# A graph layer's edge sum: weighted fp32 one-hots replaced by split fp32r messages, taken in four slots per block

## The diff under test

ScalarE first writes each gathered row times its edge weight, rounded to fp32r (`msg_h`, two groups deep). VectorE writes over the ring what is left, row times weight minus that high part, also fp32r, and builds for a whole group of four tiles one-hots without weights in one instruction. TensorE multiplies each one-hot with the high part and then with the remainder, both in fp32r. A ring place is given back per group, after TensorE's second product. Each block's groups are dealt out to four slots (group boundaries 0, n/4, n/2, 3n/4, n, rounded down), and a chunk has 16 slots: up to three per expert, from expert 0 to the second slot of expert 5. The sums alternate between PSUM banks 6 and 7. Blocks beyond the 49 real ones no longer get a group. The row numbers are stored as bytes, the gather indices are decoded in place, and the ring stays at 16 tiles.

```diff
+SLOTS = 4
+SLOT_AT = [(e, w) for e in range(EXP) for w in range(3) if (e, w) != (0, 2)][:CT * SLOTS]
-        select = sb("select", [P, GT, P])
+        select = sb("select", [P, GT, P], F32R)
+        msg_h = sb("msg_h", [P, 2 * GT, D], F32R)
-        ring = sb("ring", [P, RING, D])
+        ring = sb("ring", [P, RING, D], F32R)
# GpSimd, gathers
-                            pool.wait_ge(tiles_used, r * RING + j + SUB - RING + GT)
+                            pool.wait_ge(groups_used, r * (RING // GT) + (j // GT + 1 - RING // GT + 2))
# ScalarE
+            def messages(i, k, s_):
+                n_ = (i * CT + k) * SLOTS + s_
+                a, z = (act.value_load(slot_i[0:1, bass.ds(n_ + q, 1)], min_val=0, max_val=MAX_GROUPS) for q in (0, 1))
+                with act.Fori(a, z) as q:
+                    act.wait_ge(rows_ready, (q + 1) * GT)
+                    act.wait_ge(groups_used, q + 1)
+                    act.sem_inc(msg_go, 1)
+                    for t in range(GT):
+                        ins = nc.scalar.activation(msg_h[:, bass.ds((q % 2) * GT + t, 1), :],
+                                                   ring[:, bass.ds((q % (RING // GT)) * GT + t, 1), :].bitcast(F32), ACT.Copy,
+                                                   scale=recs[:, bass.ds(q, 1), 1, t])
+                    ins.then_inc(high_msgs, 1)
                 for e in range(EXP):
+                    if slot:
+                        slot(e, 0)
                     if e + 1 < EXP:
                         relu(i, 0, e + 1, w)
...
+                    if slot:
+                        slot(e, 1)
...
                     relu(i, 1, e, w)
+                    if slot:
+                        slot(e, 2)
# TensorE
-            def block_sum(i, k):
+            def block_sum(i, k, s_):
...
                 with pe.Fori(a, z) as q:
+                    pe.wait_ge(low_msgs, q + 1)
                     for t in range(GT):
-                        if t == 0:
-                            pe.wait_ge(rows_ready, (q + 1) * GT)
-                        pe.wait_ge(select_ready, q * GT + t + 1)
-                        mm(ps[:, 6, 0:D], select[:, t, :], ring[:, bass.ds((q % (RING // GT)) * GT + t, 1), :],
-                           start=False, stop=False).then_inc(tiles_used, 1)
+                        mm(sums, select[:, t, :], msg_h[:, bass.ds((q % 2) * GT + t, 1), :], start=False, stop=False)
+                        ins = mm(sums, select[:, t, :], ring[:, bass.ds((q % (RING // GT)) * GT + t, 1), :], start=False, stop=False)
+                    ins.then_inc(groups_used, 1)
                 for e in range(EXP):
                     if e + 1 < EXP:
                         first(i, e + 1, w)
-                    if between and e in BLOCK_AT:
-                        between(BLOCK_AT.index(e))
+                    if slot:
+                        slot(e, 0)
...
                     second(i, e, w)
+                    if slot:
+                        slot(e, 1)
...
                         third(i, e - 1, nt)
+                    if slot:
+                        slot(e, 2)
# VectorE
-            step_on(V.tensor_scalar(groups_f[:, :], groups_f[:, :], 1.0, None, ALU.max))
+            step_on(V.tensor_scalar(groups_f[:, 0:TILES], groups_f[:, 0:TILES], float(SLOTS), None, ALU.max))
-            def block(i, k, b, stored):
...
-                        V.tensor_scalar(select[:, t, :], iota[:, :], row_of[:, bass.ds(q * GT + t, 1)],
-                                        recs[:, bass.ds(q, 1), 1, t], ALU.is_equal, ALU.mult).then_inc(select_ready, 1)
+            def messages(i, k, s_):
...
                 with v.Fori(a, z) as q:
+                    v.wait_ge(high_msgs, q + 1)
+                    v.sem_inc(dve_go, 1)
                     for t in range(GT):
+                        rows_ = ring[:, bass.ds((q % (RING // GT)) * GT + t, 1), :]
+                        V.scalar_tensor_tensor(out=rows_, in0=rows_.bitcast(F32), scalar=recs[:, bass.ds(q, 1), 1, t],
+                                               in1=msg_h[:, bass.ds((q % 2) * GT + t, 1), :].bitcast(F32),
+                                               op0=ALU.mult, op1=ALU.subtract)
+                    v.wait_ge(groups_used, q + 2)
+                    V.tensor_tensor(select[:, :, :], iota[:, :].unsqueeze(1).to_broadcast([P, GT, P]),
+                                    row_of[:, bass.ds(q * GT, GT)].unsqueeze(2).to_broadcast([P, GT, P]),
+                                    ALU.is_equal).then_inc(low_msgs, 1)
```

More of the change, by code:

```diff
@@ L65 @@
 HEAD_T = 4 * RING
+MID_T = TT // 2 // RING * RING
 TQ = TT // UNIT
@@ L161, in build @@
             w1_s, w2_s = mb("w1_s", [P, KF, HID]), mb("w2_s", [P, HM, D])
+            bo_row, b2_row = mb("bo_row", [1, D]), mb("b2_row", [1, D])
+            head_mask = mb("head_mask", [P, P])
             bdq = mb("bdq", [P, P])
@@ L234, in build @@
         gathered = [sem(f"gathered{q}") for q in range(RING // SUB)]
-        rows_ready, tiles_used, select_ready = sem("rows_ready"), sem("tiles_used"), sem("select_ready")
+        rows_ready, groups_used, high_msgs, low_msgs, msg_go = (
+            sem(n) for n in ("rows_ready", "groups_used", "high_msgs", "low_msgs", "msg_go"))
         params, diag_zero, mix_done, ew_loaded, bn_ready = (
@@ L285, in ahead, with ahead_blocks, slot_of @@
             last(FULL, 0, FULL // 2)
+        def ahead_blocks(eng, first, step, last):
+            first()
+            with eng.Fori(0, FULL // 2 - 1) as it:
+                for b in (0, 1):
+                    step(it * 2 + b, b, it)
+            for i in (FULL - 2, FULL - 1):
+                step(i, i % 2, i // 2)
+            last(FULL, 0, FULL // 2)
+        def slot_of(i, e, w):
+            n = SLOT_AT.index((e, w)) if (e, w) in SLOT_AT else CT * SLOTS
+            k, s_ = n // SLOTS, n % SLOTS
+            return (k, s_) if k < (TAIL_T if isinstance(i, int) and i == FULL else CT) else None
         block = ctx.enter_context(nc.Block())
@@ L352, in gather_round @@
                         if not first:
-                            pool.wait_ge(tiles_used, r * RING + j + SUB - RING + GT)
+                            pool.wait_ge(groups_used, r * (RING // GT) + (j // GT + 1 - RING // GT + 2))
                         pool.sem_inc(pool_go, 1)
                     pool.indirect_dma_start(
-                        ring[:, j, :], None, xn_rows,
+                        ring[:, j, :].bitcast(F32), None, xn_rows,
                         bass.IndirectOffsetOnAxis(ap=gather_idx[:, half, j % HALF:j % HALF + 1], axis=0),
@@ L407, in _ @@
             for half in (0, 1):
-                sp.dma_start(gather_idx[:, half, :], idx[:, half * HALF:(half + 1) * HALF]).then_inc(idx_staged[half], 16)
+                sp.dma_start(gather_idx[:, half, :].rearrange("p (t u) -> p t u", u=UNIT),
+                             rec_idx[:, half * HALF // UNIT:(half + 1) * HALF // UNIT, 0, :]).then_inc(idx_staged[half], 16)
             sp.wait_ge(idx_ready, 2)
@@ L416, in _ @@
                         half = q * SUB // HALF
-                        sp.dma_start(gather_idx[:, half, :],
-                                     idx[:, bass.ds((r + 1) * RING + half * HALF, HALF)]).then_inc(idx_staged[half], 16)
+                        sp.dma_start(gather_idx[:, half, :].rearrange("p (t u) -> p t u", u=UNIT),
+                                     rec_idx[:, bass.ds((r + 1) * (RING // UNIT) + half * (HALF // UNIT), HALF // UNIT), 0, :]
+                                     ).then_inc(idx_staged[half], 16)
             for half in (0, 1):
@@ L647, in _ @@
             act.wait_ge(ew_loaded, 16 * LOADS)
-            for c in range(0, EW, 2):
-                nc.scalar.activation(ew_h[:, c:c + 2, :], ew_l[:, c:c + 2, :], ACT.Copy).then_inc(ew_high, 1)
+            def messages(i, k, s_):
[10 more added lines that the diff above has]
+                    ins.then_inc(high_msgs, 1)
             def c_sqrt(i):
@@ L678, in relu, with experts @@
                           scale=bn_s[:, k, c:c + 1], bias=bn_t[:, k, c:c + 1])
-            def experts(i, b, nt, between=None, next_input=None):
+            def experts(i, b, nt, slot=None, between=None, next_input=None):
                 w = max(nt * P, MIN_W)
                 for e in range(EXP):
+                    if slot:
+                        slot(e, 0)
                     if e + 1 < EXP:
@@ L687, in experts @@
                         nc.scalar.activation(wT[:, 0:nt * P], ps[0:EXP, 7, 0:nt * P], ACT.Copy).then_inc(wT_ready, 1)
-                    if e == BLOCK_AT[-1] and between:
+                    if slot:
+                        slot(e, 1)
+                    if e == SLOT_AT[-1][0] + 1 and between:
                         between()
@@ L692, in experts @@
                     relu(i, 1, e, w)
+                    if slot:
+                        slot(e, 2)
             def c_first():
+                for k in range(CT):
```

(108 more changed lines are left out.)

16 lines of the change are left out of this document (6 added, 10 removed).

## The program it belongs to

```python
xn = _layernorm(x, axis=-1)
gnn = segment_sum(edge_weight[:, None] * xn[dst], src, num_segments=6250)   # the edge sum
x = x + gnn + mix(xn)                # linear attention and MLP
z = _layernorm(x, axis=-1)
w = softmax(mean(z, axis=0) @ Wr + br)       # z has a batch of one: a share per row and expert
h = relu(bn1(z @ W1[e] + b1[e]))
h = relu(bn2(h @ W2[e] + b2[e]))
x = x + sum_e w[:, e] * (h @ Wo[e] + bo[e])
```

## Baseline

| what | before |
|---|---|
| median of 3 runs (lowest to highest) | 2675.25 us (2665.8 to 2676.35) |
| the profiled execution: its own time, its span | 2671.39 us, 2669.6 us |
| mean granted TensorE clock, share of full speed | 0.953 |
| busy: PE, PEld, DVE, ACT, POOL | 2170.8, 1630.7, 1369.6, 1042.4, 1369.9 us |
| chain that ended last, by engine | PE 68%, DVE 12%, DMA 7%, issue 5%, ACT 5%, POOL 2% |
| its largest lines | PE L884 16%, PE L913 7%, PE L840 7%; the DMA of the gathers 6% |
| gathers into the ring | 992, median 2.8 us from issue to landing |

### One profiled run, no edit

One profiled execution on the slowest core, in us unless ns is written; L12 is line 12 of the kernel. 1 busy time (PEld: TensorE's weight loads), 2 busy tenths in 40 slices (PEclk: granted clock), 3 DMA queues, 4 the chain that ended last, 5 costly groups with the idle time before them and its releaser, 6 DMA issues.

```text
span 2669.6 us, 36569 instructions
## 1 busy us (share of the span) xinstructions
PE 2170.8 (81%) x10173; PEld 1630.7 (61%) x10174; DVE 1369.6 (51%) x3272; ACT 1042.4 (39%) x1622; POOL 1369.9 (51%) x1340
## 2 busy tenths in 40 slices
PE   0002886999999985799889989899899989898998
PEld 0001554566666654577777767777777767776787
DVE  9997773222333224445454545454555545554555
ACT  5433562323334240333343333333334333343456
POOL 4994777700002017565656565656565656565620
PEclk9999997999999997799999999999999999999999
DMA  3001331212214113333333333333333333333340
GB/s 100 0 0 41 121 112 61 59 50 79 89 52 126 43 45 104 87 82 93 84 92 83 94 87 89 87 95 87 90 90 95 85 86 87 91 89 88 89 54 10
DMA packets 137224, 206.71 MB, mean 77 GB/s; under 512 B 47004, under 2 KB 100624, under 8 KB 136976
## 3 DMA queue, kind: packets, MB, share of 16 engines
q0 software_dynamic: 55072, 131.06, 18.3%
q10 hardware_dynamic: 57228, 66.83, 7.7%
q1 hardware_dynamic: 24804, 7.30, 1.2%
HBM read 175.57 MB, written 29.00 MB: 77 GB/s over the span
## 4 chain that ended last, share of the span: by engine, by line
PE 68%; DVE 12%; DMA 7%; issue 5%; ACT 5%; POOL 2%; DVEq 1%; ACTq 0%; SPq 0%; POOLq 0%
PE ps L884 16%; PE ps L913 7%; PE ps L840 7%; PE ps L832 6%; PE ps L914 6%; PE ps L915 6%; DMA ring<-xn_rows,gather_idx 6%; PE ps L939 3%; PE ps L940 3%; PE ps L941 3%; PE ps L814 2%; DVE wts L1125 2%; DVE wts L1126 2%; POOL ring L355 2%; PE ps L815 1%
## 5 line engine op out<-in xcount | busy, mean ns | idle before, releaser
L355 POOL DMA_INDIRECT ring<-xn_rows,gather_idx x992 | 977.0, 985 | 1055.4 <-PE ps L884 460.9
L884 PE MATMUL ps<-ring,select 128*128 x1976 | 535.8, 428 | 160.6 <-SPq L414 144.6
L659 ACT ACTIVATE whole<-ps,bn_t,bn_s 128x512 f32<-128x512 f32 (+1 forms) x416 | 320.3, 770 | 746.5 <-PE ps L915 477.3
L884 PEld LDWEIGHTS ps<-ring,select 128*128 128x128 f32 x1976 | 388.5, 209 | 285.3 <-issue 221.9
L1354 DVE TENSOR_TENSOR h_l<-whole,h_h 128x512 fp32r<-128x512 f32 (+1 forms) x416 | 275.8, 672 | 259.2 <-ACT h_h L660 257.8
L1311 DVE TENSOR_SCALAR select<-iota,row_of,recs 128x128 f32<-128x128 f32 x988 | 296.1, 350 | 219.0 <-PE ps L884 187.0
L660 ACT ACTIVATE h_h<-ps,bn_t,bn_s 128x512 fp32r<-128x512 f32 (+1 forms) x416 | 317.6, 763 | 0.0
L338 POOL DMA_INDIRECT edge_table<-units,adr x233 | 226.6, 972 | 103.2 <-issue 77.3
L939 PE MATMUL ps<-ew_h,h_h 128*128 128x256 f32 x784 | 221.5, 283 | 4.7 <-DVE x L1347 4.7
L940 PE MATMUL ps<-ew_l,h_h 128*128 128x256 f32 x784 | 219.1, 279 | 0.0
L941 PE MATMUL ps<-ew_h,h_l 128*128 128x256 f32 x784 | 218.6, 279 | 0.0
(11 more groups left out here) (217 smaller groups left out, 3067.8 us busy)
## 6 DMA issues: line engine op xcount, KB each, us to landing
ring<-xn_rows,gather_idx POOLq DMA_INDIRECT x992, 2.8
xa<-in_x ACTq DMA_DIRECT2D x26, 512.0 KB, 3.6
xn_rows<-xa_n ACTq DMA_DIRECT2D x13, 512.0 KB, 3.0
xmid<-xmT ACTq DMA_DIRECT2D x13, 512.0 KB, 2.7
xmT<-xmid ACTq DMA_DIRECT2D x13, 512.0 KB, 6.1
xa_n<-xn_rows ACTq DMA_DIRECT2D x13, 512.0 KB, 5.8
cx<-xm_rows ACTq DMA_DIRECT2D x13, 512.0 KB, 4.8
xm_rows<-xa ACTq DMA_DIRECT2D x12, 512.0 KB, 3.4
```

What stands on the lines that cost most here:

```text
L355: pool.indirect_dma_start(ring[:, j, :], None, xn_rows, bass.IndirectOffsetOnAxis(ap=gather_idx[:, half, j % HALF:j % HALF + 1], axis=0),) ...
L659: nc.scalar.activation(whole[:, half, 0:w], src_, func, **k)
L884: mm(ps[:, 6, 0:D], select[:, t, :], ring[:, bass.ds((q % (RING // GT)) * GT + t, 1), :], start=False, stop=False).then_inc(tiles_used, 1)
```

## Expected

The gathers, with a four-group ring, were to bound chunks at 120 us, TensorE alone needing 95. Eleven full chunks save 10 us each, the tail some 15; with small first-chunk losses 2675 - 125 = 2550 us, range 2440 to 2645.

## Timing with the edit

New time over old: 1.063, so slower.

The changed kernel took 2840.07 us, the median of four runs (2831.46 to 2845.72), against 2672.53 us for the kernel before: a ratio of 1.063 (95% interval 1.059 to 1.066). The forecast was 2550 us.

A forecast was written before the change was run, and what follows sets the result against it.

The forecast's parts named there:

- The last group needs some 10 us to land and pass ScalarE, VectorE and TensorE: End of a chunk's gathers: some 10 us for the last group, after 80 us for the other 16 groups.
- 3.9 us of work had been put down for ScalarE and VectorE: A group's messages: estimated 1.5 us for four rows writes on ScalarE and about 2.4 us on VectorE.
- The gathers being the new bound: Expert stage: GpSimd's gathers and the four-group ring, not TensorE, set the pace at 120 us per chunk.
- Two fp32r products cost half of the fp32 tile on TensorE: Sums on TensorE: two products cost 0.24 us a tile against 0.48; four blocks fall from some 55 to about 20 us.
- the 95 us of the forecast: TensorE's need per chunk if it alone counted: 75 us for the experts and about 20 for four blocks' sums.
- Chunks of 138 us and 2750 us as the worst case, by a ring that four groups don't cover: Strongest way to slower: a group's turn takes over 27 us instead of 20; chunks last 138 us, time about 2750.
- The chance of 0.10 for a slower kernel: Whole kernel: chances given were faster 0.82, same 0.08, slower 0.10.
- Gathers at 1.25 us each: GpSimd in the expert stage: 0.95 + 0.30 us per gather, so 100 us per chunk.

The follow-up runs named there:

- slots alone: The changed kernel's slots, PSUM banks and 16-tile ring, with the sums of the kernel before and no split messages: 2574.74 us, 0.963 of the kernel before.
- messages alone: The changed kernel's split messages, with all four slots of a block at one place as in the kernel before: 3063.05 us, 1.145 of the kernel before.

## Review

### Why the forecast was wrong

The main cause: making the split messages (the weighted rows as a high part from ScalarE and a remainder from VectorE) holds TensorE at slot after slot. A chunk below is the expert work of four blocks with the sums of the next four. With the same slots and the sums of the kernel before, TensorE waited for VectorE 3.3 of 1000 us, a chunk took 123.3 us and the kernel 2575 us, 4% faster than before; with the messages it waited 209.8 us, a chunk took 144.0 us and the kernel 2840 us. That is 30 us of waiting in a chunk where there had been less than half a microsecond. Beside the slots alone the messages cost 265 us; the slots had gained about 100 of the 2677 us before, and the two together make the loss that was measured. In 157 of the 209.8 us VectorE was at the messages' own remainders and one-hots.

- *"The last group needs some 10 us to land and pass ScalarE, VectorE and TensorE", once per chunk.* This is the step that failed. The path was priced about right (a group took 4.8 us from ScalarE's first message to the first product, where 3.9 us of work had been put down for ScalarE and VectorE), but it was counted once, at the end of the gathers, as if all other groups were made ready ahead. They aren't: ScalarE and VectorE come to a slot in program order, behind the rectified values of the expert, and TensorE waited for VectorE ahead of 13 groups a chunk, 2.3 us on average, 30 us in all. In the slot that took 4.8 us TensorE idled for 3.00 of them. That the program order is the reason is read from the programs and this slot; no run shows it by itself.
- *"The gathers being the new bound", 120 us a chunk.* The slots without the messages come near the number (123.3 us), but there TensorE was busy for 930 of 1000 us and waited 54 for rows, so the gathers aren't shown to be the bound even there. For the whole change they are not: with three of four gathers left out a chunk still took 140.4 us. The trace after had GpSimd busy without a break through the slots, which invited the same mistake a second time; only taking the gathers away showed that TensorE's wait for VectorE remains.
- *Two fp32r products cost half of the fp32 tile on TensorE.* Right where TensorE runs dense: starts 0.12 us apart. But behind a wait of 1.71 us they stood 0.21 us apart, at a granted clock of 0.50 of 2.4 GHz, that is 1.2 GHz. Where TensorE waited for VectorE 3.3, 209.8 and 264.5 of 1000 us (slots alone, the whole change, messages alone), the mean granted clock was 0.98, 0.89 and 0.76; in the kernel before it was 0.95. Not every wait was followed by the lower level: behind the one of 3.00 us the clock stayed at 1.00. The Trainium skill's page "TensorE: Matmul & The Clock Gate" (Part 1) ties the clock to how busy TensorE is; the order of the three runs (0.98, 0.89, 0.76) agrees. TensorE's busy time in a chunk fell from 119 to 112 us only, not to the 95 us of the forecast. By the clock records of the traces TensorE was busy at 1.2 GHz for 172 of 1000 us, and for 88 in the kernel before. If 2.4 GHz would have halved these, the lower clock costs 12 us a chunk instead of 6, by estimate, a third of the 19 us that 80 tiles at 0.24 us less would have saved. The rest of the gap isn't accounted for.
- *Chunks of 138 us and 2750 us as the worst case, by a ring that four groups don't cover.* The direction was named, by the wrong part. That each engine works in order behind expert work was seen there, but charged to the ring: a ring of six groups gave 3.5 us a chunk, of 12.6 that a chunk had grown. The chance of 0.10 for a slower kernel was small for a change that puts ScalarE and VectorE's remainders between the gathers and the products.
- *Gathers at 1.25 us each.* They took 1.08 us instead of 0.95, beside the 0.30 us between them. Building the one-hots by instructions with one tensor operand brought this to 1.05 us, and a chunk went from 144.0 to 143.5 us. This is a side cost.

What stays open is which link of the path would have to go. Messages of the first slot made earlier (1.8 us a chunk), one-hots before the remainders (1.9), a larger ring (3.5) and rows that are always there (3.6) each gave little of the 20.7 us between the slots with and without the messages. Messages one slot ahead cost 6.5 us a chunk, and TensorE's wait for VectorE stayed near 200 us of 1000. ScalarE then waited 186 us for the two groups of high parts that TensorE hadn't used, but with a larger ring this fell to 98 us and TensorE's wait to 194 only. Whether deeper buffers for high parts and one-hots, or less work for VectorE on a group, would free TensorE wasn't tried.

### What to carry to other kernels

When a change moves work from the bound engine to engines that have room, price each point where the bound engine waits for them, in their program order, and count it as often as it occurs; a busy share of 57% says nothing of when the result is ready. Take such a change apart before judging it: here one half alone gained 4%, the other alone lost 14%, and both together lost 6%. An engine that seems to run without a break is shown to be the bound only if taking its work away brings back the time that it is said to cost: here it brought back 62 us of a loss of 168.

### What the runs showed of the hardware

Gathers (indirect DMAs issued by GpSimd) took longer beside some VectorE instructions and not beside others. In the eleven chunks of the changed kernel (1114 to 2699 us of its trace) the 430 gathers that overlapped a comparison or subtraction of two tensors in SBUF (the one-hots, or the experts' remainders) took 1.23 us on average, and 281 of them over 1 us. The 214 beside the messages' remainders without those, which also read two tensors in SBUF, took 0.96 us. The other 236 took 0.95 us, and none of them over 1 us. The weighted one-hots of the kernel before, with one tensor operand, left the gathers at 0.95 us.

The Trainium skill's page "SBUF — State Buffer" (Who interferes with whom) says that a VectorE instruction with two SBUF inputs contends with a GpSimd instruction that reads SBUF. The 1.23 us against 0.95 agree with it, if a gather's reading of its indices from SBUF counts as such; the messages' remainders, at 0.96 us, don't, and here the measurement decides.
